# A Mamba block with a gated feed-forward net: work of the first tiles moved between engines and stages

**Profiler page.** The page is one execution under the profiler, slowest core; times in us unless marked ns, Lnnn a source line. Parts: engine busy times, 40 slices in busy tenths (PEclk is TensorE's granted clock), DMA queues, the critical chain, the costliest instruction groups (busy, mean ns, idle before and its releaser), DMA issues.

```text
span 1236.5 us, 19222 instructions
## 1 busy us (share of the span) xinstructions
PE 1206.6 (98%) x6524; PEld 1014.8 (82%) x6524; DVE 775.1 (63%) x1356; ACT 646.5 (52%) x1213; POOL 232.5 (19%) x210
## 2 busy tenths in 40 slices
PE   8899999999999999999999999999999999999996
PEld 6678888888888878788888888888888888888886
DVE  6898888889898888855525326345363362543623
ACT  6788888878787878756224124142141231422420
POOL 0526153534434261610000000000000000000000
PEclk9999999999999999999999999999999999999999
DMA  8112121212213131134400101001001010010000
GB/s 298 63 64 91 65 90 58 75 61 79 91 57 112 57 89 64 65 126 170 192 1 1 34 1 34 0 0 34 0 0 34 0 34 0 0 34 0 18 1 18
DMA packets 31128, 68.37 MB, mean 55 GB/s; under 512 B 3952, under 2 KB 22512, under 8 KB 29168
## 3 DMA queue, kind: packets, MB, share of 16 engines
q1 hardware_dynamic: 31088, 67.84, 15.8%
HBM read 59.43 MB, written 22.03 MB: 66 GB/s over the span
## 4 chain that ended last, share of the span: by engine, by line
issue 53%; POOL 0%; DVE 0%; POOLq 0%; DVEq 0%
POOL rsv_b L1863 0%; DVE o_sb L1933 0%; POOLq L1861 0%; DVEq L1704 0%; POOL rsv L235 0%; POOLq L440 0%
## 5 line engine op out<-in xcount | busy, mean ns | idle before, releaser
L1849 ACT ACTIVATE full<-bank,scale 128x512 f32<-128x512 f32 x128 | 88.3, 690 | 383.9 <-PE bank L1754 383.9
L1754 PE MATMUL bank<-hB_lo,h_sb 128*128 128x512 f32 x512 | 200.2, 391 | 0.0
L1754 PE MATMUL bank<-hB_hi,h_sb 128*128 128x512 f32 x512 | 199.6, 390 | 0.0
L1754 PE MATMUL bank<-hA_hi,h_sb 128*128 128x512 f32 x512 | 199.3, 389 | 0.0
L1754 PE MATMUL bank<-hA_lo,h_sb 128*128 128x512 f32 x512 | 199.2, 389 | 0.0
L1909 DVE CAST hA_hi<-full 128x512 fp32r<-128x512 f32 x64 | 27.3, 427 | 185.7 <-ACT full L1849 185.7
L1863 POOL TENSOR_TENSOR rsv_b<-mv_b,eps 128x4 f32<-128x4 f32 x8 | 10.7, 1343 | 624.3 <-DVE mv_b L187 624.3
L1754 PEld LDWEIGHTS bank<-hA_hi,h_sb 128*128 128x128 f32 x512 | 96.1, 188 | 20.1
L1754 PEld LDWEIGHTS bank<-hA_lo,h_sb 128*128 128x128 f32 x512 | 96.1, 188 | 20.1
L1754 PEld LDWEIGHTS bank<-hB_hi,h_sb 128*128 128x128 f32 x512 | 96.3, 188 | 19.2
L1754 PEld LDWEIGHTS bank<-hB_lo,h_sb 128*128 128x128 f32 x512 | 96.2, 188 | 19.1
(11 more groups left out here) (227 smaller groups left out, 2990.5 us busy)
## 6 DMA issues: line engine op xcount, KB each, us to landing
chk_xh<-w_ffn SPq DMA_DIRECT2D x16, 704.0 KB, 4.1
ffn_raw<-w_ffn SPq DMA_DIRECT2D x8, 1408.0 KB, 7.6
h_sb<-ffn_raw SPq DMA_DIRECT2D x2, 4096.0 KB, 19.0
xT<-x_t SPq DMA_DIRECT2D x8, 512.0 KB, 4.6
x_res<-x SPq DMA_DIRECT2D x8, 512.0 KB, 3.8
x_rows<-x SPq DMA_DIRECT2D x8, 512.0 KB, 3.3
x_in<-x_rows SPq DMA_DIRECT2D x8, 512.0 KB, 4.5
x_in<-x SPq DMA_DIRECT2D x7, 512.0 KB, 4.6
```

The lines of the kernel that those rows point to most:

```text
L1754: ins = pe.matmul(o, a_, b_, start=first and n == 0, stop=last and n == 1, skip_group_check=True)
L1849: nc.scalar.activation(full[:, n % FULL, :], b[:], ACT.Gelu, scale=scale[:, 1 + n // KH, n % KH:n % KH + 1]).then_inc(s_gd, 1)
```

**Timings so far.**

- median of 3 runs: 1238.65 us (1235.75 to 1239.66)
- profiled execution, its time: 1238.24 us
- profiled execution, span in the trace: 1236.5 us
- TensorE (PE) matmul: 1206.6 us, 98%
- VectorE (DVE): 775.1 us, 63%
- ScalarE (ACT): 646.5 us, 52%
- GpSimd (POOL): 232.5 us, 19%
- first phase: until about 574 us

**Task.**

```python
def mamba2(xn, ...):
    zxbcdt = xn @ w_in                       # 256 -> 512 (z) + 768 (xbc) + 8 (dt)
    xc = silu(causal_conv4(xbc) + conv_b)    # 512 channels xh, 128 B, 128 C
    dt = softplus(dt_raw + dt_bias);  a = dt * -exp(a_log);  u = dt[..., None] * xh
    # by chunks of tokens: y_diag = (C B^T * exp(segsum(a))) u,
    # states = B^T (decay * u), carried from chunk to chunk, y_off = C state * exp(a_cum)
    y = y_diag + y_off + d_skip[:, None] * xh
    g = rmsnorm(y * silu(z)) * norm_w
    return g @ w_out

h = x + mamba2(rmsnorm(x), ...)
x = layernorm(x + h + square(relu(rmsnorm(h) @ w_fc)) @ w_proj)
# second block: w1, w2: 256 -> 1024; h1, h2: 1024 -> 1024; w3: 1024 -> 256 (ternary weights, scaled)
f = silu(x @ w1) * (x @ w2); f = gelu(f @ h1); f = gelu(f @ h2)
x = layernorm(x + f @ w3)
```

**Patch.** Seven moves; the arithmetic stays the same, and one operation is split over other engines.

- Head: tile 1 of x is loaded ahead of w_out, its root mean square is made in the head (ScalarE), its spread is issued ahead of the residual and its normalisation is made at the head's end (VectorE); its split into high and low parts moves forward within the first tile.
- w_out's scaled high parts (ScalarE) and low parts (VectorE) move from the head into the first tile.
- The factors `from_s` of the sums are made by one VectorE instruction in place of four of ScalarE; w_fc's high part goes the other way, from VectorE in the head to ScalarE in the first tile.
- ScalarE's order in the head: the activations of the convolution come between the last evictions.
- In the DMA queue, every tile: xT and the spread of the next tile, a wait for its landing, then the residual.
- Last tile, VectorE: `scores(2)` ahead of `mask_exponents(3)`.
- The release of the four banks of the feed-forward phase is given by ScalarE at the end of the first phase instead of the start of the second.

```diff
@@ SyncE
                 sp.dma_start(w_in_st[:, :, Z], w_in_rows[:, :, Z]).then_inc(s_wz, 16)
+                load_x(1, TILE * D)
                 dst, hi, lo, src = staged[1]
...
                 load_half(0, 0)
+                load_xT(1, TILE)
+                spread_rstd(1)
                 load_residual(0, 0)
-                load_x(1, TILE * D)
-                load_xT(1, TILE)
                 copy_piece(0)
-                spread_rstd(1)
+                load_x(2, 2 * TILE * D)
                 load_half(1, PART)
-                load_x(2, 2 * TILE * D)
                 load_half(2, 2 * PART)

                 def tile(i, at, at_x, at_xT, at_out, piece, half, next_half):
-                    load_residual(i, at)
                     if at_xT is not None:
                         load_xT(i + 1, at_xT)
                         spread_rstd(i + 1)
+                        sp.wait_ge(s_rsl, 16 * i + 16)
+                    load_residual(i, at)
@@ ScalarE, iteration
                     rows(w, i, 1)
-                    if more:
+                    if mlp and more:
                         x_rms(step, i + 1)
+                    if not mlp:
+                        out_hi()
...
+                    if not mlp:
+                        xn_hi(1)
                     decays(w, i, 1)
...
                     decays(w, i, 2)
+                    if not mlp:
+                        split_hi(2, s_fhi)
                     rows(w, i, 2)
                     yT(w, 0)
-                    if more:
+                    if more and mlp:
                         xn_hi(i + 1)
@@ ScalarE, head
+                def out_hi():
+                    st, hi = staged[1][:2]
+                    act.wait_ge(s_stage[1], 16)
+                    for k in range(KI):
+                        nc.scalar.activation(hi[:, k, :], st[:, k * D:(k + 1) * D], ACT.Copy,
+                                             scale=norm_w_sb[:, k:k + 1]).then_inc(s_nwh, 1)
...
-                st, hi = staged[1][:2]
-                act.wait_ge(s_stage[1], 16)
-                for k in range(KI):
-                    nc.scalar.activation(hi[:, k, :], st[:, k * D:(k + 1) * D], ACT.Copy,
-                                         scale=norm_w_sb[:, k:k + 1]).then_inc(s_nwh, 1)
+                x_rms(step, 1)
                 w = w_head
                 act.wait_ge(s_wlo, 1)
                 softplus(step, w)
                 for m in CONV_ORDER[:3]:
                     xbc(w, 0, m)
                 sums_hi(0)
-                for m in CONV_ORDER[3:]:
-                    xbc(w, 0, m)
+                xbc(w, 0, CONV_ORDER[3])
                 conv_silu(0, 0)
+                xbc(w, 0, CONV_ORDER[4])
                 conv_silu(0, 1)
+                xbc(w, 0, CONV_ORDER[5])
                 z_silu(w, 0, 0)
+                conv_silu(0, 2)
                 z_silu(w, 0, 1)
-                conv_silu(0, 2)
+                conv_silu(0, 3)
                 z_silu(w, 0, 2)
-                conv_silu(0, 3)
+                conv_silu(0, 4)
                 z_silu(w, 0, 3)
-                conv_silu(0, 4)
-                act.wait_ge(s_clo, 2)
-                act.wait_ge(s_own, 4)
-                for c in range(CH):
-                    ins = nc.scalar.activation(from_s[:, c, :], cum_s[:].bitcast(F32), ACT.Copy,
-                                               scale=own_chunk[:, c:c + 1])
-                ins.then_inc(s_dop, 1)
                 conv_silu(0, 5)
@@ ScalarE, end of the first phase (it was the first instruction of the second)
+                act.sem_inc(s_gd, B_ACT_BANKS)
@@ VectorE, iteration
                     scores(w, i, 0)
                     if mlp:
                         x_plus_h(i - 1, before)
+                    if not mlp:
+                        out_lo(0, KI)
+                    if not mlp:
+                        xn_lo(1)
                     y_diag(step, w, i, 0)
...
                     y_off(w, i, 1)
-                    if more:
+                    if more and mlp:
                         norm_x(i + 1)
                     yT(w, 0)
                     y_diag(step, w, i, 1)
-                    if more:
+                    if more and mlp:
                         xn_lo(i + 1)
                     state(step, i, 1)
+                    if not more:
+                        scores(w, i, 2)
                     mask_exponents(w, 3)
                     gate(w, i, 1)
                     if not mlp:
                         fc_lo(1)
-                    if not more:
-                        scores(w, i, 2)
                     add_out(w, i, 0)
@@ VectorE, head
-                out_lo(0, KI // 2)
...
                 dt_and_a(step, 0)
-                out_lo(KI // 2, KI)
...
                                         own_head[:].unsqueeze(2).broadcast_to([P, HEADS, P]), ALU.mult).then_inc(s_dop, 1)
-                fc_hi()
+                nc.vector.tensor_tensor(from_s[:], cum_s[:].bitcast(F32).unsqueeze(1).broadcast_to([P, CH, P]),
+                                        own_chunk[:].unsqueeze(2).broadcast_to([P, CH, P]), ALU.mult).then_inc(s_dop, 1)
+                norm_x(1)
```

More of the change, by code:

```diff
@@ L315, in post_ln_block @@
         s_s3 = sem("s3_loaded")
+        s_gd = sem("ffn_act_item_drained")
         s_w = [sem(f"{n}_loaded") for n in ("w1", "w2")]
@@ L1003, in fc_square, with split_hi @@
                     nc.scalar.activation(m_hi[:, j % MB, :], m, ACT.Copy).then_inc(s_mh, 1)
-                def split_hi(n):
+                def split_hi(n, done):
                     act.wait_ge(s_stage[n], 16)
-                    nc.scalar.activation(flat3(staged[n][1]), staged[n][0], ACT.Copy).then_inc(s_whi, 1)
+                    nc.scalar.activation(flat3(staged[n][1]), staged[n][0], ACT.Copy).then_inc(done, 1)
                 def iteration(w, i, before, more):
@@ L1011, in iteration @@
                     per = C_STEPS + X_STEPS + DT_STEPS
-                    step = Steps(act, s_as, X_STEPS + DT_STEPS + per * i)
+                    step = Steps(act, s_as, X_STEPS + DT_STEPS + per * i + (0 if mlp else X_STEPS))
                     rows(w, i, 0)
@@ L1076, in iteration @@
                     if not mlp:
-                        split_hi(3)
+                        split_hi(3, s_whi)
                     if mlp:
@@ L1101, in iteration @@
                         z_silu(w, i + 1, 1)
-                    assert step.n == (per if more else C_STEPS), step.n
+                    assert step.n == (per - (0 if mlp else X_STEPS) if more else C_STEPS), step.n
+                def out_hi():
[4 more added lines that the diff above has]
+                                             scale=norm_w_sb[:, k:k + 1]).then_inc(s_nwh, 1)
                 step = Steps(act, s_as, 0)
@@ L1130, in _ @@
                 sums_hi(0)
-                for m in CONV_ORDER[3:]:
-                    xbc(w, 0, m)
+                xbc(w, 0, CONV_ORDER[3])
                 conv_silu(0, 0)
+                xbc(w, 0, CONV_ORDER[4])
                 conv_silu(0, 1)
+                xbc(w, 0, CONV_ORDER[5])
                 z_silu(w, 0, 0)
+                conv_silu(0, 2)
                 z_silu(w, 0, 1)
-                conv_silu(0, 2)
+                conv_silu(0, 3)
                 z_silu(w, 0, 2)
-                conv_silu(0, 3)
+                conv_silu(0, 4)
                 z_silu(w, 0, 3)
-                conv_silu(0, 4)
-                act.wait_ge(s_clo, 2)
-                act.wait_ge(s_own, 4)
-                for c in range(CH):
-                    ins = nc.scalar.activation(from_s[:, c, :], cum_s[:].bitcast(F32), ACT.Copy,
-                                               scale=own_chunk[:, c:c + 1])
-                ins.then_inc(s_dop, 1)
                 conv_silu(0, 5)
-                assert step.n == X_STEPS + DT_STEPS
+                assert step.n == 2 * X_STEPS + DT_STEPS
                 iteration(w_first, 0, None, True)
@@ L1358, in sums_lo, with out_lo @@
                                                 ALU.subtract).then_inc(s_clo, 1)
[L1360 to L1364, removed]
+                def out_lo(first, last):
+                    st, hi, lo, _ = staged[1]
+                    for k in range(first, last):
+                        dve.wait_ge(s_nwh, k + 1)
+                        nc.vector.scalar_tensor_tensor(out=lo[:, k, :], in0=st[:, k * D:(k + 1) * D],
+                                                       scalar=norm_w_sb[:, k:k + 1], in1=hi[:, k, :].bitcast(F32),
+                                                       op0=ALU.mult, op1=ALU.subtract).then_inc(s_nw, 1)
                 def fc_lo(k):
@@ L1575, in iteration @@
                     assert step.n == (per - (0 if mlp else 1) if more else CM_STEPS - 1), step.n
[L1577 to L1584, removed]
                 nc.vector.memset(keep[:], -1).then_inc(s_start, 1)
@@ L1691, in post_ln_block @@
         s_gi = sem("ffn_act_item_ready")
-        s_gd = sem("ffn_act_item_drained")
```

(1 more changed line is left out.)

**Predicted.** TensorE, 98% busy, was taken to bound the kernel, with time won only where it waits or its clock falls. Terms 0.8 + 0.5 + 1.8 + 0.8 + 0.2 = 4.1 us gave 1234.5 us, range 1230.0 to 1238.0.

**After the run.** The kernel needs nearly the same time, 0.4% less.

The changed kernel takes 1234.78 us (median of 7 runs, 1231.92 to 1235.35) against 1238.65 us (median of 7 runs beside them, 1235.75 to 1243.4). The ratio is 0.996, its 95% interval 0.9944 to 0.9976: faster by 0.4%. The profiled execution took 1234.83 us, its span is 1233.1 us, 3.4 us less than before.

A forecast was written before the change was run, and what follows sets the result against it.

The forecast's parts named there:

- 0.8 us won in the head: Head: state factors on VectorE bring the last convolution activation about 1.1 us sooner; VectorE finishing both factors later leaves 0.8 us.
- 0.5 in the first tile: First tile: normalisation (1.46 us) moves to VectorE's idle stretch and TensorE's 0.53 us wait for low parts goes; 0.5 us gained.
- 1.8 in the loop: Loop: without 512 KB ahead, the spread row comes over 1 us sooner, easing TensorE's waits for turned y; 1.8 us gained.
- 0.8 in the last tile: Last tile: scores first takes the gate's 0.90 us off the path, exponent banks free later; 0.8 us gained, clock still falling.
- 0.2 at the phase boundary: Phase boundary: the moved bank release removes little of the 1.26 us, as engines' first instructions start at 574; 0.2 us gained.
- the way to a slower kernel: First state update: VectorE's low parts before first y idle TensorE 2 us more, clock halves 4 us; about 1240 us, chance 0.05.
- the longest waits: Head: TensorE's two waits for the last activated convolution, 1.39 us and 1.15 us, called its two longest holes.

**Why the total was right and most of its terms were not.**

**The main cause of the gain is the order of the loop's transfers.** The 1/rms row that the next tile's normalisation needs no longer stands behind the 512 KB residual, and nothing large is issued until it has landed. Put alone into the old kernel, this order took 1233.03 us against 1242.9 beside it; the change without it took 1241.67 us against 1239.69, slower than the old kernel. In all five traces that have this order and the wait, the stretch from the first projection of tile 1 to the loop's last exponents is 5.2 to 5.35 us shorter than in the first trace of the kernel before. Without the order the stretch varies: it was 1.0 us longer than in that trace in the change without the order, and 2.9 us longer in the old kernel's second trace.

**That the total came out is luck in good part.** Forecast were 0.8 us won in the head, 0.5 in the first tile, 1.8 in the loop, 0.8 in the last tile and 0.2 at the phase boundary, 4.1 us in all. Set against the old trace by the start of the same matmul (the account: after less before), the new one has 0.9 won, 4.7 lost, 5.35 won, 1.9 won and nothing, 3.4 us in all (3.9 us between the medians, 1234.78 against 1238.65). Two large errors, in the first tile and in the loop, largely cancel.

**The loop: right mechanism, size too small.** The forecast was that a shorter way of the row frees TensorE of its wait for the low part of turned y, worth 1.8 us. It was worth 5.35 us. Three things were missed. First, the wait as listed, 2.8 us in four waits, is not the whole loss. Before, the exponent product that had to wait started at 249.77, 1.70 us behind the first of the transposes ahead of it (at 248.07); in the changed kernel the same distance is 251.06 - 250.70 = 0.36 us. So 1.34 us were lost where the row says 1.10, since the drawn end of a pipelined matmul covers the start of the wait. The product behind it with w_out waits for VectorE too, and loses some 0.2 us more in each tile. The Trainium skill says in "Perfetto Trace Analysis", section "Identifying the Most-Contended Engine", that matmul busy share is no good measure of how far TensorE is from its limit, because matmuls are pipelined. Here it is 98% in both kernels. Second, not only the 512 KB residual went from ahead of the row. The residual is issued only when its buffer is free, and the 512 KB of the next tile's transposed x were held behind it: both went out at 237.3 to 237.9, just ahead of the row's store at 239.53. In the new order the transposed x goes out at 217.78, long before the store at 242.13, and the next transfer follows the store after 1.42 us in place of 2.94. Third, the row's load was slowed from behind too: without the wait for its landing, with the residual and a 1408 KB copy right behind it, only 3.8 of 5.2 us were won. Holding the residual cost nothing: issued at 247.74, it landed after 3.7 us and was first used at 255.7. The Trainium skill, "DMA: Bandwidth & Descriptors", section "Two DMAs through the same engine are not ordered", says that within one queue of one DMA engine descriptors start in order but are pipelined; a small store that takes longer behind 1024 KB of loads fits the first half of that.

**The first tile: the step that failed.** Forecast was a gain of 0.5 us, as the normalisation leaves VectorE's full stretch and TensorE's 0.53 us wait for low parts goes. Both happened. But w_out's low parts and xn's, put ahead of the first y, had no term in the sum, and they made the first state 2.4 us late (47.22 against 44.80). TensorE stood 3.05 us, and its clock was at 1.2 GHz from 46.6 to 53.4 us: 4.7 us lost, 2.9 of them by the end of the wait. The forecast had named this, 2 us of idle time and a halved clock, but only as the way to a slower kernel, with a chance of 0.05; it came true in this stretch, and the undersized loop term hid it in the sum. With the same operations moved behind the second weighting of scores the hole was gone and the first tile lost 1.75 us. How much the hole costs depends on the clock: where the same order of work met a clock that fell earlier, in the change without the loop's order, the first tile lost 2.8 us; in a second trace of the change it lost 5.05.

**Why these operations were so long.** In the head they had taken 0.46 to 0.48 us each. In the first tile three of the four took 1.26 us, one per GpSimd operation of 1.22 us beside them. With GpSimd held until they were done they took 1.90 us together, not 4.30. Moved to a later place in the tile, three took 0.47 us and the fourth, beside a GpSimd operation again, 1.26 us. The Trainium skill, "SBUF — State Buffer", section "Who interferes with whom", says that a VectorE instruction with two SBUF inputs contends with a GpSimd instruction that reads SBUF, over a shared port pair that is an exclusive lock. The traces agree.

**The head: right in size, not in which wait goes.** 0.8 us was forecast and 0.87 us was there at the first exponent product. The forecast was that, with the state factors on VectorE, the last activation comes 1.1 us sooner, and that the factors then set the start. The wait for that activation fell by 0.4 us only, from 1.15 to 0.75, and the wait for the factors gave some 0.3 us back. Most of the gain is the 1.39 us wait before it, which went: between 30.8 and 35.2 us of the old trace the account moves by 1.5 us. There ScalarE now activates the convolution ahead of the last eviction. The forecast called these two the longest waits. One of 1.47 us ahead of them was overlooked, and it only moved forward. The size is luck too. In the changed kernel's trace the clock fell at about 16 us and in the old one's it did not. Like compared with like, the head wins 1.3 to 1.4 us: where the clock fell, the changed head is 0.87, 1.07 and 1.35 us ahead of the first trace of the kernel before and the old head 0.14 and 0.49 us behind it; where it did not, the changed one is 1.52 and 1.57 us ahead and the old one 0 and 0.45.

**The last tile: wrong in size and in the clock.** Forecast was 0.8 us with the clock still falling, as the gate's 0.90 us leaves the path to the scores. Scores ahead of the mask brought the next y forward by 0.08 us only, in this trace and by 0.07 to 0.08 in the four others that have it, because the exponent banks came free later, which was named but taken for less. Of the other 1.8 us, 0.2 are the loop's, 0.35 came at the turning of x1, and 1.2 as the clock did not fall at 527. All five traces with the new order here kept the clock. Of the four with the old order three lost it; the fourth, with the loop's order alone, stood the same 1.45 us and kept it. So the reordering may be what keeps the clock up, but that is not shown.

**The phase boundary: nothing.** 0.2 us was forecast for the earlier release of the banks. The first matmul of the second phase waits 1.26 us as before; the release by ScalarE used to end this wait, now TensorE's own sequencer does. The account stays at -3.41 us across it.

**What to carry to other kernels.**

A small transfer that an engine waits for goes ahead of the large ones in its queue, and the large ones behind it are held until it has landed, if they have time. Work moved into an engine's idle time is to be placed behind what the bottleneck engine waits for next, and costed at the length it has there, with GpSimd beside it. Where TensorE's instruction order stays the same, the starts of the same matmul in two traces give a ledger that shows losses and gains which a total hides.

**What was not expected of the hardware.**

- Idle stretches of 1.25 to 1.5 us on TensorE were sometimes followed by 3.4 us at half clock (the kernel before: 527 us; its second trace: 252 us; the change without the loop's order: 43 us) and sometimes not (the order alone: granted clock 1.00 after 1.45 us idle in the last tile). In the kernel before and in the loop's order alone every engine but SyncE has the same instructions here.
- The clock also fell at about 16 us for 3.4 us in five of the nine profiles (the change twice, the kernel before once, the loop's order alone, and the change with GpSimd held back) and stayed up in the same heads in the other four. At 19.13 us the change was 1.09 us behind, at 20.37 still 0.61; at the end of the head such a fall cost about 0.5 us in these traces.
- The kernel before, whose TensorE waits for VectorE and a transfer in most tiles, took 1238.65, 1239.69 and 1242.9 us in three series; the changed kernel took 1234.78 and 1233.71 us in two.
